# Turning the last two heads on TensorE between quantised attention and a mixture of experts

## What was changed

Of the last tile, heads 14 and 15 are no longer transposed by DMA. ScalarE writes head 14 as 16-bit words too, TensorE multiplies both with an identity matrix in blocks of 128 columns, VectorE (head 14) and ScalarE (head 15) copy the four banks of each back as integers. Head 14 needs no unpacking by GpSimd. The identity is made earlier. The rows of tile 6 are split into halves by VectorE alone, before by ScalarE and VectorE. The closeness of the first six tiles is computed after the last attention rows are cut. The first expert's gate weights get their low half in three groups of columns: one before the gate of tiles 6 and 7, one behind the gathered rows, the rest behind the low half of the up weights. All of expert 1's weights are loaded after the first gathers. Fillers are added between the parts of the first slot list and their numbers changed elsewhere.

```diff
@@ -44,6 +44,7 @@
 GATED = (slice(0, QT - 2), slice(QT - 2, QT))
...
 X1_BANKS = (5, 2)
+PROB_BANKS = ((0, 1, 2, 3), (4, 5, 0, 1))
 PASSES = ((0, 0), (0, 1), (1, 0))
@@ -153,6 +154,9 @@
         staged = [view(spare, at, 2048, F32) for at in (6144, 8192, 4096, 10240)]
...
         p_T_int = [view(work, 4096 + 1024 * n, 1024, I16, "p (c t q) -> p c t q", t=KT // 2, c=2) for n in (0, 2)]
+        last_int = [view(work, 2048 + 1024 * n, 1024, I16) for n in range(2)]
+        last_bits = [view(work, 2048 + 1024 * n, 1024, F16) for n in range(2)]
+        last_T = [view(work, 6144 + 1024 * n, 1024, I16) for n in range(2)]
         att = view(work, 8192, 512, F32)
@@ -278,7 +282,8 @@
         select_ready, list_full, slots_ready = sem("select_ready"), sem("list_full"), sem("slots_ready")
...
         selT_in = [sem(f"selT_in{c}") for c in range(2)]
-        ident_ready = sem("ident_ready")
+        ident_ready, first_cut = sem("ident_ready"), sem("first_cut")
+        probs_turned, probsT_out = ([sem(f"{n}{l}") for l in range(2)] for n in ("probs_turned", "probsT_out"))
         att_turned, attT_out, x1_turned = (sem(n) for n in ("att_turned", "attT_out", "x1_turned"))
@@ -397,16 +402,16 @@
                 passed()
...
-            def store_rows(j):
+            def store_rows(j, output=True):
                 sp.wait_ge(x1_cut, j + 1)
...
                 keep_rows(j)
-                if not isinstance(j, int):
+                if output:
                     add_to_output(j)
...
-            def transpose_tile(i, first, after_rows):
-                for h in range(H):
+            def transpose_tile(i, first, after_rows, count=H):
+                for h in range(count):
                     u = H * i + h
@@ -422,17 +427,18 @@
                         load_weights(0, 0, [(h - 9) // 2])
...
                         transpose_attention(i - 1, 1)
-                    if h == H - 1:
+                    if h == count - 1:
                         transpose_attention(i, 0)
...
             transpose_tile(1, False, False)
-            with sp.Fori(2, QT) as i:
+            with sp.Fori(2, QT - 1) as i:
                 transpose_tile(i, False, True)
+            transpose_tile(QT - 1, False, True, H - 2)
             add_to_output(QT - 2)
-            store_rows(QT - 2)
+            store_rows(QT - 2, False)
             load_weights(0, 0, [2])
@@ -452,10 +458,9 @@
                     load_weights(k0 + 1, 1)
...
                 else:
-                    load_weights(1, 1, [0])
                     for landed in gathered[0]:
                         sp.wait_ge(landed, 16)
-                    load_weights(1, 1, [1, 2])
+                    load_weights(1, 1)
                 with sp.Fori(0, E // 2 - 1) as i:
@@ -676,7 +681,6 @@
             with pool.Fori(2, QT - 1) as i:
...
             attention_tile(QT - 1, True, False)
-            unpack(QT - 1, 14)
@@ -837,8 +841,11 @@
                     act.wait_ge(bias_made, u + 1)
...
                         act.wait_ge(probsT_in[h % 4], 64 * i + 16 * (h // 4))
-                    scores = staged[h % 4] if h % 2 else staged[h % 4].rearrange("p (c k) -> p c k", c=2)
-                    nc.scalar.activation(p_int[h % 4], scores, ACT.Exp, bias=exp_bias[:, h % 4:h % 4 + 1], scale=-1.0,
+                    words = h % 2 or not following and h == H - 2
+                    if words and h % 2 == 0:
+                        act.wait_ge(unpacked, 8 * i + 6)
+                    scores = staged[h % 4] if words else staged[h % 4].rearrange("p (c k) -> p c k", c=2)
+                    nc.scalar.activation(last_int[h % 2] if words and h >= H - 2 else p_int[h % 4], scores, ACT.Exp, bias=exp_bias[:, h % 4:h % 4 + 1], scale=-1.0,
                                          accum_out=p_sum[:, h:h + 1]).then_inc(exp_done, 1)
@@ -866,16 +873,18 @@
                 nc.scalar.activation(g_inh[:, tiles, :], bank(LOGIT_BANKS[n])[:, tiles.start * E:tiles.stop * E].rearrange("p (t e) -> p t e", e=E),
...
-            act.wait_ge(exp_done, H * QT)
+            for g in range(DK):
+                act.wait_ge(probs_turned[1], g + 1)
+                nc.scalar.activation(last_T[1][:, 512 * g:512 * g + 512], bank(PROB_BANKS[1][g]), ACT.Copy, scale=SUBNORMAL).then_inc(probsT_out[1], 1)
             exp_logits(0)
-            cut_rows(QT - 2)
-            cut_weights(0, 0, 0)
             act.wait_ge(att_ready, 2 * QT)
...
                                      ).then_inc(attT_out, 1)
+            act.wait_ge(exp_done, H * QT)
+            cut_weights(0, 0, 0)
             cut_weights(0, 0, 1)
@@ -1165,6 +1174,10 @@
             def tokens(v):
...
+            def cut_columns(columns):
+                return nc.vector.scalar_tensor_tensor(w_hl[0][0][:, 1, :, columns], w_raw[0][:, :, columns], WS, w_hl[0][0][:, 0, :, columns],
+                                                      ALU.mult, ALU.subtract)
+
             def closeness(n):
@@ -1201,20 +1214,26 @@
...
             dve.wait_ge(tri_ready, 5)
+            dve.wait_ge(q_now_ready, 4 * QT)
+            own.link(nc.vector.tensor_copy(slot_now[:, :], token[:, 2, :]))
+            nc.vector.tensor_scalar(ident, slot_row[:, 0:P], slot_now[:, 0:1], None, ALU.is_equal).then_inc(ident_ready, 1)
             dve.wait_ge(x1_squared, QT - 1)
...
             rsqrt(own, var, y, t)
+            for g in range(DK):
+                dve.wait_ge(probs_turned[0], g + 1)
+                nc.vector.tensor_scalar(last_T[0][:, 512 * g:512 * g + 512], bank(PROB_BANKS[0][g]), SUBNORMAL, None, ALU.mult).then_inc(probsT_out[0], 1)
             nc.vector.tensor_scalar(x1_norm, x1, x1_mean[:, :], y, ALU.subtract, ALU.mult).then_inc(x1_normed, 1)
-            dve.wait_ge(q_now_ready, 4 * QT)
-            own.link(nc.vector.tensor_copy(slot_now[:, :], token[:, 2, :]))
-            nc.vector.tensor_scalar(ident, slot_row[:, 0:P], slot_now[:, 0:1], None, ALU.is_equal).then_inc(ident_ready, 1)
+            dve.wait_ge(x1_normed, QT - 1)
+            dve.wait_ge(x1T_in, 16 * (QT - 2))
+            dve.wait_ge(rows_stored, 16 * (QT - 2))
+            nc.vector.tensor_copy(x1_hl[:, 0, :], x1_norm).then_inc(x1_hi, 1)
+            rows_low(QT - 2)
             invert_sums(QT - 1, 1)
-            closeness(0)
-            rows_low(QT - 2)
-            cut_weights(0, 0, 0)
             divide(QT - 1, 1)
...
             nc.vector.tensor_tensor(att_hl[:, 1, 1, :], att[:, 256:512], att_hl[:, 1, 0, :], ALU.subtract).then_inc(att_cut, 1)
+            closeness(0)
             compare(0)
@@ -1233,6 +1252,8 @@
             nc.vector.tensor_copy(tok_T[:, DK:2 * DK, (QT - 1) * P:QT * P], bank(X1_BANKS[1]).rearrange("p (k t) -> p k t", k=DK)).then_inc(x1T_out[1], 1)
...
             nc.vector.memset(masks[:, QT * E:QT * E + E], 0.0)
+            dve.wait_ge(w_hi[0], 1)
+            cut_columns(slice(0, P)).then_inc(first_cut, 1)
             closeness(1)
@@ -1269,7 +1290,9 @@
                 dve.wait_ge(rows_turned[1], t + 1)
...
                                       ).then_inc(rows_out[1], 1)
+            cut_columns(slice(P, 2 * P)).then_inc(first_cut, 1)
             cut_weights(0, 0, 1)
+            cut_columns(slice(2 * P, D)).then_inc(w_ready[0], 1)
             cut_weights(0, 0, 2)
@@ -1408,7 +1431,7 @@
             for b in range(2):
...
-            def values(i, h, after=False):
+            def values(i, h, after=False, last=False):
                 n = h // HQ
@@ -1416,7 +1439,9 @@
                     pe.wait_ge(proj_out, i)
...
                     pe.wait_ge(vT_in, 16 * DK)
-                if h % 2:
+                if last:
+                    pe.wait_ge(probsT_out[h % 2], DK)
+                elif h % 2:
                     pe.wait_ge(probsT_in[h % 4], 64 * i + 16 * (h // 4 + 1))
@@ -1503,10 +1528,18 @@
                     ins = nc.tensor.matmul(out[:, c * P:c * P + P], rows[:, c * P:c * P + P], ident, start=True, stop=True)
...
-            def keep_busy(b, n):
+            def keep_busy(b, n, columns=512):
...
                 for _ in range(n):
-                    nc.tensor.matmul(bank(b), key_parts[:, 0, 0:P], key_parts[:, 0, 0:512], start=True, stop=True)
+                    nc.tensor.matmul(bank(b)[:, 0:columns], key_parts[:, 0, 0:P], key_parts[:, 0, 0:columns], start=True, stop=True)
+
+            def turn_probs(n):
+
+                pe.wait_ge(exp_done, H * QT - 1 + n)
+                for g, b in enumerate(PROB_BANKS[n]):
+                    if b < g:
+                        pe.wait_ge(probsT_out[0], b + 1)
+                    turn(bank(b), last_bits[n][:, 512 * g:512 * g + 512], probs_turned[n])
@@ -1515,14 +1548,15 @@
             pe.wait_ge(x1T_in, 16 * (QT - 2))
...
             pe.wait_ge(scores_taken, 2 * H * QT)
-            keep_busy(2, 9)
+            pe.wait_ge(ident_ready, 1)
+            turn_probs(0)
+            keep_busy(4, 4)
+            turn_probs(1)
             for h in (H + 2, H + 3):
                 values(QT - 1, h - (7 if h % 2 else 5), True)
```

(17 more changed lines are left out.)

## The computation

```python
# attention: H = 16 heads of 32
q = fq_sym(q * scale, axis=-1); k = fq_sym(k, axis=-1); v = fq_sym(v, axis=2)
attn = softmax(einsum('bhqd,bhkd->bhqk', q, k))
attn = fq_unsigned(attn, axis=-1)              # round to 0..255 steps of max/255
out = einsum('bhqk,bhkd->bhqd', attn, v); out = out @ Wp + bp
x = x + out
# experts, on y = layernorm(x)
inh = sigmoid(y @ Wr / temperature)
in_zone = (inh >= LOWER) & (inh <= UPPER); distance = |inh - 1/e|
weights = exp(-distance / 0.1) * in_zone       # top 2 of exp(-distance / 0.3) if none is in the zone
weights = weights / sum(weights)
h = silu(y @ Wg[e]) * (y @ Wu[e]); out = sum_e weights[e] * (h @ Wd[e])
x = x + out
```

## The kernel as it stood

| | before |
|---|---|
| median of 3 executions | 782.18 us (781.91 to 783.18) |
| the profiled execution | 779.5 us, span 777.7 us |
| busy: PE, DVE, ACT, POOL | 82%, 76%, 58%, 48% of the span |
| granted TensorE clock, mean | 0.951 |
| granted clock, 470 to 474 us and 474 to 478 us | 0.82 and 0.76 |
| granted clock, 495 to 500 us and 500 to 505 us | 0.64 and 0.67 |
| DMA share in 466:470, 470:474, 474:478, 478:482 us | 1.07, 1.05, 1.04, 1.20 |
| a gate matrix (Wg, 1,024 KB), issue to landing, median of 8 | 5.9 us |

### Profiler output for the unedited kernel

One profiled execution on the slowest core, in us unless ns is written; L12 is line 12 of the kernel. 1 busy time (PEld: TensorE's weight loads), 2 busy tenths in 40 slices (PEclk: granted clock), 3 DMA queues, 4 the chain that ended last, 5 costly groups with the idle time before them and its releaser, 6 DMA issues.

```text
span 777.7 us, 16165 instructions
## 1 busy us (share of the span) xinstructions
PE 635.5 (82%) x5091; PEld 301.8 (39%) x5091; DVE 591.6 (76%) x1119; ACT 452.6 (58%) x527; POOL 372.8 (48%) x408
## 2 busy tenths in 40 slices
PE   2999989665777666677767778789999999999993
PEld 0434333132333333243434345344444444444441
DVE  4887697898999999999999998774646447465330
ACT  4234238487888889898888886134434334443321
POOL 2254441744557676767676753105433453344403
PEclk9999999597999999998999899899999999999997
DMA  8968837799998989898989899339898796966704
GB/s 234 275 141 176 189 72 142 133 152 226 182 158 158 202 161 204 159 203 163 202 164 196 165 194 201 118 134 133 236 244 148 218 245 159 239 164 180 131 12 56
DMA packets 333644, 133.54 MB, mean 172 GB/s; under 512 B 307876, under 2 KB 307876, under 8 KB 333608
## 3 DMA queue, kind: packets, MB, share of 16 engines
q1 hardware_dynamic: 326440, 116.32, 70.5%
q0 software_dynamic: 7168, 16.78, 10.8%
HBM read 44.33 MB, written 12.58 MB: 73 GB/s over the span
## 4 chain that ended last, share of the span: by engine, by line
PE 36%; issue 26%; DVE 13%; ACT 8%; DMA 6%; SPq 5%; POOL 3%; DVEq 1%; ACTq 0%; POOLq 0%
PE psum L1352 32%; ACT work L841 5%; DMA work<-work 4%; DVE spare L1119 3%; SPq L320 2%; SPq L419 2%; DVE values_region L981 1%; PE psum L1462 1%; DVE values_region L978 1%; POOL spare L628 1%; DVE k_amax L975 1%; DVE work L953 1%; DVE exp_bias L1126 1%; DMA resid<-in_x_dram 1%; DMA work<-in_L_xattn_Wq_dram 1%
## 5 line engine op out<-in xcount | busy, mean ns | idle before, releaser
L841 ACT ACTIVATE work<-spare,exp_bias 128x2048 uint8<-128x2048 f32 (+1 forms) x128 | 256.2, 2002 | 52.3 <-DVE exp_bias L1126 47.1
L1119 DVE TENSOR_SCALAR_CACHE_REDUCE spare<-psum,q_step_now,s_first 128x1024 f32<-128x1024 f32 x128 | 169.7, 1330 | 0.0
L1119 DVE TENSOR_SCALAR_CACHE_REDUCE spare<-psum,q_step_now 128x1024 f32<-128x1024 f32 x128 | 163.5, 1278 | 4.8 <-PE psum L1462 3.4
L586 POOL CAST work<-work 128x2048 int16<-128x2048 uint8 x64 | 120.8, 1893 | 86.8 <-DMA work<-work 76.7
L1462 PE MATMUL psum<-keys_region,work 128*128 128x512 f16 x256 | 90.9, 453 | 54.7 <-DVE spare L1119 51.7
L1462 PE MATMUL psum<-keys_region,bias_hl 128*128 128x512 f16 x256 | 79.3, 394 | 37.3 <-DVE spare L1119 37.2
L688 POOL DMA_INDIRECT work<-x_rows,slot_tok x32 | 49.5, 1547 | 105.3 <-DVE slot_w L1291 75.7
L700 POOL DMA_INDIRECT out_dram<-keys_region,slot_tok x32 | 50.4, 1576 | 84.3 <-ACT keys_region L913 76.8
L1425 PEld LDWEIGHTS psum<-values_region,work 128*128 128x128 f16 x2048 | 70.3, 97 | 48.4 <-DMA work<-work 17.4
L1352 PE MATMUL psum<-work,spare 128*128 128x512 f16 (+1 forms) x396 | 84.4, 373 | 1.9 <-DVE work L1270 1.9
L1352 PE MATMUL psum<-work,keys_region 128*128 128x512 f16 x384 | 84.0, 379 | 0.0
(11 more groups left out here) (203 smaller groups left out, 938.9 us busy)
## 6 DMA issues: line engine op xcount, KB each, us to landing
spare<-in_L_ffn_Wg_dram SPq DMA_DIRECT2D x8, 1024.0 KB, 5.9
spare<-in_L_ffn_Wu_dram SPq DMA_DIRECT2D x8, 1024.0 KB, 7.8
spare<-in_L_ffn_Wd_dram SPq DMA_DIRECT2D x8, 1024.0 KB, 14.2
work<-in_ctx_dram SPq DMA_DIRECT2D x4, 1024.0 KB, 6.4
work<-work SPq DMA_TRANSPOSE x187, 3.8
token_region<-in_L_xattn_Wkv_dram SPq DMA_DIRECT2D x2, 1024.0 KB, 8.9
resid<-in_x_dram SPq DMA_DIRECT2D x2, 1024.0 KB, 8.3
x_rows<-work SPq DMA_DIRECT2D x8, 256.0 KB, 2.2
```

Of the source, the lines that this page charges most:

```text
L586: nc.gpsimd.tensor_copy(p_T_int[h % 4 // 2], pair_bytes[h % 4 // 2]).then_inc(unpacked, 1)
L841: nc.scalar.activation(p_int[h % 4], scores, ACT.Exp, bias=exp_bias[:, h % 4:h % 4 + 1], scale=-1.0, accum_out=p_sum[:, h:h + 1]).then_inc ...
L1119: nc.vector.tensor_scalar(staged[h % 4][:, 1024 * c:1024 * c + 1024], psum[:, 2 * slot:2 * slot + 2, :].rearrange("p b k -> p (b k)"), q_s ...
```

## Expected

One serial chain, from the last tile's attention to the experts, was taken to set the end. Turning -1.8, closeness +0.6, fillers +0.3 and clock -0.9 gave -1.8 us: 780.4 us, 8 in 10 between 778.0 and 782.6.

## Measured

Change in run time: -0.39%.

The changed kernel took 778.60 us in the median of 16 executions (777.02 to 780.76), the kernel before 781.79 us beside it (779.88 to 785.18). The ratio is 0.9961 with a 95% interval of 0.9947 to 0.9976, so about 3.0 us less (1.9 to 4.1). The first profiled execution of the changed kernel was its slowest, 780.76 us with a span of 779.0 us, and that of before, 779.5 us, one faster than all 16; the two pages side by side show a span that is longer by 1.3 us.

A forecast was written before the change was run, and what follows sets the result against it.

The forecast's parts named there:

- The turning: Last tile, heads 14 and 15: transposing on TensorE ends the last value products near 479.6 instead of 481.36 us, 1.8 us gained.
- What ends the wait: Before the last attention rows' division: ScalarE's last copy (0.60 us) ends near 478.5, value products near 479.6; VectorE's copies end earlier.
- Closeness of the first six tiles: Between the last attention rows and the projection's sum: VectorE had 0.51 us idle there, so about 0.6 us is given back.
- The first gate columns: First expert's gate weights: the cut of the first columns fits in a pause, with no cost in the sum.
- Fillers and clock: First slot list and behind it: added fillers cost about 0.3 us, a partly restored TensorE clock gains 0.9 us.
- The danger named: Expert 1's first matrix loads near 515 instead of 491 us; its cuts make TensorE wait 3 to 4 us; time 784 us.

## Afterwards

### Why the prediction was right in direction and too small

**Main cause.** The kernel took 3.0 us less (ratio 0.9961, 0.9947 to 0.9976) because the last two heads' transposes left the DMA and, in the same stroke, VectorE's cut of the first gate weights (3.49 us in the first trace of before, 2.29 us with the turning) left the place that the DMA wait had covered. Neither does it alone. With the DMA transposes put back and all else as changed, the kernel took 782.18 us against 779.78 us (ratio to before 0.9994, 0.9974 to 1.0014); with the turning kept and the weights cut whole ahead of the division, 782.51 us (0.9998, 0.9985 to 1.0011). In both the division of the last attention rows began 7.3 to 7.5 us behind the last exponential, as in the kernel before (7.54 us in the mean of five traces); with both parts together it began 4.6 us behind it (three traces).

**The turning, forecast -1.8 us, measured -2.9 us.** The forecast had the value products of the last heads end 1.8 us earlier and the division of the attention rows follow them at once. This step was mis-sized. It assumed that TensorE would again be at half clock (1.2 of 2.4 GHz) while it turned, as in the first trace of before (0.82 and 0.76 granted in 470 to 478 us). In all three traces of the changed kernel the grant there was 1.00: four fillers took 1.03 us and not 1.7, and head 15 was turned 2.2 us behind the last exponential instead of 3.6. Where half clock fell just ahead of the turning (0.52 and 0.63 granted in 466 to 474 us, in the changed kernel with the fillers behind the second gate logits as before), the division still began 4.92 us behind the last exponential. The Trainium skill, in "TensorE: Matmul & The Clock Gate", part 1, has back-to-back products of 512 columns starting every 215.7 ns at full and every 426.7 ns at half clock; the traces agree within 7%, with twelve fillers in 2.75 us at full clock (0.229 us each, second trace of the changed kernel) and ten in 4.43 us at half (0.443 us each).

**What ends the wait, forecast ScalarE's last copy and the value products, was VectorE.** The value products end 3.9 us behind the last exponential, the division begins 0.8 us later. VectorE's four copies (2.48 us) and then 0.54 + 0.43 + 0.69 + 0.20 us of work for tile 6's rows and for the sums fill its time without a gap. The prediction took VectorE's copies to be off the path because they end before ScalarE's; it did not add what VectorE had to do behind them, nor that VectorE comes to them late. In the first trace of the changed kernel head 14's blocks were turned from 474.36 us on, and VectorE began its first copy at 476.02, right behind its steps of the layer norm. One of these, on 128 x 1 elements, took 1.84 us where its like took 0.22, and ended together with GpSimd's unpacking of head 12 beside it (473.26 to 475.15 us):

```profile
473.26 1.89 POOL L591 CAST work<-work 128x2048 int16<-128x2048 uint8 x1
473.32 1.84 DVE L1165 SCALAR_TENSOR_TENSOR ln_b<-ln_rstd,ln_a 128x1 f32<-128x1 f32 x1
```

The other two traces of the changed kernel have the same with 1.80 us. What an earlier start of the copies would give was not run, nor was the cast of tile 6's rows (0.43 us), ScalarE's work before, given back to ScalarE.

**Closeness of the first six tiles computed ahead of the projection's sum, forecast +0.6 us, was right at equal clock.** From the division to the sum it is 3.11 us in the two traces of before with the projection at full clock and 3.71 to 3.73 in the three of the changed kernel. But in three of five traces of before the half clock fell on the projection and the same path took 4.27 to 4.39 us, so in the mean the changed kernel pays nothing here (-0.1 us). One trace of before was too little to see that.

**The first gate columns.** Their cut (0.68 us) was forecast to fit into a pause of VectorE, and does: from the projection's sum to the mask it is 10.91 us against 10.86.

**Fillers and clock, forecast +0.3 and -0.9 us, measured +0.7 us.** The forecast charged 0.3 us for the fillers put into the first slot list and took 0.9 us off for the clock that they would partly restore. This step failed. The added fillers did not hold the clock at the place that mattered: in all three traces of the changed kernel half clock (0.50 to 0.56) covers 490 to 494 us, just where ten fillers stand ahead of the count of tokens, and they run 1.0 us past the mask, the table of which token goes to which expert, that the count needs. In the five traces of before nine fillers stood there, and the count began 0.06 us behind the mask in the two with full clock and 0.55 us in the three with half clock. Nor was there 0.9 us to be had behind the slot list: from the slots to the unbroken products it is 11.15 us with twelve fillers at full clock in 2.75 us, 11.33 us with eleven mostly at half clock in 4.61 us (first trace of before), and 11.04 to 11.59 us over all eight traces; in the trace with 11.15 us the next products waited for the gathered rows. The fillers inside the slot list cost nothing at full clock (3.70 us from the count to the slots, 3.71 before) and 0.4 us at half (4.11 us). With the old numbers of fillers, nine ahead of the mask, none inside the list and eleven behind it, the kernel took the same time (ratio to before 0.9955 against 0.9954), and from the mask to the unbroken products it is 16.37 us with the old numbers and 16.39 us in two of the three traces with the new (17.17 us in the third, where the half clock lasted through the slot list). So the added fillers neither gave nor cost anything that the time shows, and most of the +0.7 us is the half clock at this place: in the kernel before the same path took 15.5 us in the two traces with full clock and 15.9 to 16.4 us in the three with half clock.

**The danger named did not come true.** It was that expert 1's weights, loaded only behind the gathers, would hold up ScalarE and VectorE and make TensorE wait 3 to 4 us. The first matrix was loaded from 515.96 us as foreseen and landed in 5.2 us, with 383 to 416 GB/s on the DMA from 520 to 525 us; ScalarE cut it at 521.16, and TensorE waited for no weights. What the later loads gave or cost by themselves was not run.

**Sum.** The traces give -2.9 - 0.1 + 0.7 = -2.3 us for the stretch between the last exponential and the unbroken products, the measurement -3.0 us (-1.9 to -4.1). The other 0.7 us is inside that interval and not settled. The traced executions don't hold it: five of before and three of the changed kernel differ by 1.8 us over the whole span. Beside the -2.3 us there are -0.3 us behind the stretch, mostly from a 2.2 us wait in front of expert 1 in one trace of before that no other trace had, and +0.8 us ahead of it: the last exponential ended between 474.1 and 475.0 us before and between 474.7 and 475.6 us after. Of these 0.8 us, 0.7 are there by 190 us, in a part that the change leaves as it was. The forecast total, -1.8 us, came as near as it did in part by luck, with terms that missed in opposite directions: the turning by 1.1 us too small and the fillers by 1.3 us too favourable, while the closeness was charged at a clock that before did not usually have.

### What to carry to other kernels

When a wait is removed, ask what work stood in its shadow: that work must move too, or it becomes the new wait. Here neither half was worth anything without the other, and both together were worth 3 us. Before pricing an effect of the clock, take several traces of the same kernel, since its falls shift between executions; and count fillers so that they end ahead of what they bridge even at half clock, or let them go.

### What was not expected of the hardware

- Executions of one kernel differ in where the half clock falls: the grant in 482 to 486 us was 1.00, 1.00, 0.57, 0.57 and 0.62 in five traces of before, and this alone moved the path from the division to the projection's sum by 1.2 us.
- VectorE's cut of 128 x 2048 elements took 3.49 us in four traces of before, where GpSimd unpacked 128 x 2048 bytes during its first 1.35 us, and 3.98 us in the fifth, where the two overlapped for 1.84 us. In each, 2.14 us of the cut ran after GpSimd had ended. Without that neighbour the same cut takes 2.28 to 2.30 us, also at 599.11 us in the first trace of before with a DMA share of 1.20, while the share was 1.14 during the cut of 3.49 us. So it is GpSimd's unpacking that holds VectorE back, and not the DMA.
- A head turned on TensorE takes 1.06 us for its sixteen blocks; four copies out of PSUM come on top, 2.48 us on VectorE or 2.06 us on ScalarE, and overlap with it. The same head through the DMA took 6.11 us (from 474.24 us, first trace of before), with a DMA share of 1.04 to 1.20. The Trainium skill, in "VectorE: DVE Perf Modes", section "The three transpose paths", has TensorE ahead of the DMA for a 128 x 128 block too (390 against 1309 ns); a single block by DMA was not run here.
